# Turned value products, two-batch routing and bf16 row tables in a two-layer attention and mixture-of-experts kernel

**Profile.** The page is one execution under the profiler, slowest core; times in us unless marked ns, Lnnn a source line. Parts: engine busy times, 40 slices in busy tenths (PEclk is TensorE's granted clock), DMA queues, the critical chain, the costliest instruction groups (busy, mean ns, idle before and its releaser), DMA issues.

```text
span 412.1 us, 8062 instructions
## 1 busy us (share of the span) xinstructions
PE 327.1 (79%) x2723; PEld 242.7 (59%) x2723; DVE 229.2 (56%) x683; ACT 172.0 (42%) x343; POOL 146.7 (36%) x174
## 2 busy tenths in 40 slices
PE   0998989889999999999999996612699787887500
PEld 0756557457666676664666665602699777776500
DVE  2728699497845424286777778388143333323132
ACT  8242323532474454446677772100344332332231
POOL 9111120110635422312000004002777777777622
PEclk9999999999999999999999998555599999999955
DMA  7910000000132333466334001100111112112182
GB/s 215 373 19 2 0 0 2 1 2 0 40 77 49 87 97 91 163 222 192 98 97 121 12 2 52 51 1 2 45 53 45 49 49 51 46 49 44 37 228 77
DMA packets 31785, 29.25 MB, mean 71 GB/s; under 512 B 4961, under 2 KB 27687, under 8 KB 31362
## 3 DMA queue, kind: packets, MB, share of 16 engines
q1 hardware_dynamic: 29250, 24.08, 19.8%
q0 software_dynamic: 2496, 4.66, 4.2%
HBM read 21.38 MB, written 7.80 MB: 71 GB/s over the span
## 4 chain that ended last, share of the span: by engine, by line
PE 29%; issue 9%; POOL 8%; DVE 7%; DMA 4%; ACT 1%; SPq 1%; POOLq 0%; ACTq 0%; DVEq 0%
PE bank L1176 20%; POOL arena L579 6%; PE bank L1433 5%; POOL expert_out L593 2%; PE bank L1451 2%; DMA expert_out<-arena,to_i 2%; DMA arena<-normed,from_i 1%; DMA shared<-expert_out 1%; PE bank L1285 1%; DVE shared L1130 1%; DVE shared L1128 1%; SPq L472 1%; PE bank L1457 1%; PE bank L1517 0%; DVE X L1169 0%
## 5 line engine op out<-in xcount | busy, mean ns | idle before, releaser
L605 ACT ACTIVATE arena<-bank 128x128 f32<-128x128 f32 (+1 forms) x71 | 23.1, 352 | 91.1 <-PE bank L1517 61.1
L543 POOL TENSOR_SCALAR veps<-mv 128x4 f32<-128x4 f32 x16 | 4.0, 250 | 147.9 <-DVE mv L786 147.8
L579 POOL DMA_INDIRECT arena<-normed,from_i x39 | 38.4, 986 | 19.8 <-issue 11.0
L593 POOL DMA_INDIRECT expert_out<-arena,to_i x39 | 39.5, 1013 | 12.3 <-issue 11.1
L1176 PE MATMUL bank<-arena 128*128 128x128 f32 x312 | 43.1, 283 | 0.0
L1176 PE MATMUL bank<-w_s,arena 128*128 x312 | 41.8, 278 | 0.0
L1176 PEld LDWEIGHTS bank<-arena 128*128 128x128 f32 x312 | 39.5, 198 | 0.0
L1176 PE MATMUL bank<-W,spec 128*128 128x128 f32 (+1 forms) x128 | 37.8, 439 | 1.8 <-ACT arena L605 1.8
L1176 PEld LDWEIGHTS bank<-w_s,arena 128*128 128x128 f32 x312 | 38.6, 195 | 0.1
L1164 DVE COPY arena<-bank 128x128 f32<-128x128 f32 x39 | 11.4, 292 | 48.7 <-DMA expert_out<-arena,to_i 32.1
L1176 PE MATMUL bank<-xT,up_s 128*128 128x512 f32 x72 | 37.7, 605 | 0.0
(11 more groups left out here) (199 smaller groups left out, 633.4 us busy)
## 6 DMA issues: line engine op xcount, KB each, us to landing
w_s<-in_w SPq DMA_DIRECT2D x2, 1024.0 KB, 5.8
shared<-expert_out SPq DMA_DIRECT2D x8, 256.0 KB, 5.1
stack<-w_s SPq DMA_DIRECT2D x8, 192.0 KB, 2.8
shared<-stack SPq DMA_DIRECT2D x16, 96.0 KB
stack<-arena SPq DMA_DIRECT2D x8, 192.0 KB, 4.2
arena<-stack SPq DMA_DIRECT2D x16, 96.0 KB
w_s<-in_w SPq DMA_DIRECT2D x2, 768.0 KB, 8.2
X<-in_x_t SPq DMA_DIRECT2D x4, 256.0 KB, 7.2
```

The lines of the kernel that those rows point to most:

```text
L579: nc.gpsimd.indirect_dma_start(ex[:, i % NX], None, normed[:, :], bass.IndirectOffsetOnAxis(ap=from_i[:, i:i + 1], axis=0)).then_inc(ex_lo ...
L593: nc.gpsimd.indirect_dma_start(expert_out[:, :], bass.IndirectOffsetOnAxis(ap=to_i[:, i:i + 1], axis=0), ey[:, i % 4], None, bounds_check= ...
L605: return nc.scalar.activation(dst, src, ACT.Copy)
```

**Old kernel.**

| | before |
|---|---|
| time, median of 3 runs | 414.31 us (413.11 to 415.25) |
| profiled execution, its own time | 413.9 us |
| profiled execution, span | 412.1 us |
| TensorE busy | 327.1 us (79%) |
| TensorE weight loads busy | 242.7 us (59%) |
| VectorE busy | 229.2 us (56%) |
| ScalarE busy | 172.0 us (42%) |
| GpSimd busy | 146.7 us (36%) |
| mean granted TensorE clock | 0.919 |

**Computes.**

```python
def _L1_xattn_ref(q, k, v, mask, Wq, bq, Wk, bk, Wv, bv, Wo, bo):
    B, S, D, H = (2, 256, 128, 16)
    ...
    scores = jnp.einsum('bhqd,bhkd->bhqk', Q, K) * DK ** (-0.5)
    scores = jnp.where(mask == 0, -jnp.inf, scores)
    attn = jax.nn.softmax(scores, axis=-1)
    out = jnp.einsum('bhqk,bhkd->bhqd', attn, V)
    ...
    return out @ Wo.T + bo

def _L1_ffn_ref(x, router_w, w1, w2):
    logits = jnp.einsum('nc,ec->ne', xf, router_w)
    probs = jax.nn.softmax(logits, axis=-1)
    top_w, top_i = jax.lax.top_k(probs, TOP_K)
    top_w = top_w / jnp.sum(top_w, axis=-1, keepdims=True)
    comb = jnp.einsum('nk,nke->ne', top_w, jax.nn.one_hot(top_i, E, dtype=xf.dtype))
    h = jax.nn.gelu(jnp.einsum('nc,ech->enh', xf, w1), approximate=False)
    y = jnp.einsum('enh,ehc->enc', h, w2)
    out = jnp.einsum('ne,enc->nc', comb, y)
    return out.reshape(B, T, C)
x = x + _L0_xattn_ref(_layernorm(x, axis=-1), ctx_1024, ...)
x = x + _L0_ffn_ref(_layernorm(x, axis=-1), ...)
x = x + _L1_xattn_ref(_layernorm(x, axis=-1), ctx_1024, ctx_1024, mask_1x1xSxS2_ik0, ...)
x = x + _L1_ffn_ref(_layernorm(x, axis=-1), ...)
```

**Change tried.**

- Value products: the turned probabilities (128 x 64) are the weights and the value columns (18) stream, so that the result stands with queries on the partitions. The copy of the heads on ScalarE and their transpose on TensorE are gone, VectorE reads the product's bank itself, and the pipeline is one step shorter.
- Filler products (512 columns, f32) come into steps 33 to 36 of the loop on TensorE and, three of them, behind the row tables.
- Routing of the last block in two batches: 12 tiles, then 4. The last group's gate products go to another bank.
- Row tables: one_hi is bf16 and 40 wide. Token p * 16 + t stands in row p of tile t, where it was t * 128 + p, so that stores of normed and loads of expert_out have runs of 2 KB in DRAM, where they had 512 B.
- The last addition to x moves from GpSimd to VectorE. The zeroing of V2 moves from GpSimd to ScalarE. ScalarE runs a Silu and a Gelu on a small table of zeros ahead of the first real ones.

```diff
 NX = 8
-KEEP_AT = {2: 1, 3: 1, 5: 1, 6: 1}
+EW = ET + 1
+KEEP_AT = {2: 1, 3: 1, 5: 1, 6: 1, 33: 1, 34: 1, 35: 1, 36: 1}
 NW = 4
...
         id_b = sb("id_b", [P, P], BF16)
         nil = sb("nil", [CP, P], BF16)
...
         tile_s = sb("tile_s", [P, NC])
-        nth_s = sb("nth_s", [P, 1])
+        nth_s = sb("nth_s", [P, TOP])
         start_s = sb("start_s", [P, NT])
...
         one_lo = shared[:, 0:NC * P // 2].bitcast(BF16).rearrange("p (n k) -> p n k", n=NC)
-        one_hi = shared[:, NC * P // 2:NC * (P // 2 + ET)].rearrange("p (n k) -> p n k", n=NC)
-        row_hi = shared[:, NC * (P // 2 + ET):NC * (P // 2 + 2 * ET)].bitcast(BF16).rearrange(
+        one_hi = shared[:, NC * P // 2:NC * (P + EW) // 2].bitcast(BF16).rearrange("p (n k) -> p n k", n=NC)
+        row_hi = shared[:, NC * (P + EW) // 2:NC * (P + 3 * EW) // 2].bitcast(BF16).rearrange(
             "p (n a k) -> p n a k", n=NC, a=2)
...
         oT = Ct[:, 8:10, :]
         orec = sb("orec", [P, 2, HB, 2])
...
         turn_b = {(r, g): bank[g % 2] if r == 2 else bank[7] for r in range(PT) for g in range(NG)}
-        turn_b[0, 1], turn_b[1, 3] = bank[6], bank[5]
+        turn_b[0, 1] = bank[6]
         up_b, spread_b, acc_b, logit_b = bank[0:2], bank[2:4], bank[4:6], [bank[7], bank[3]]
+        last_logit_b = bank[2]
         side_b = bank[6]
-        s_b, prbT_b, o_b, ot_b, y_b = [bank[4], bank[6]], bank[0:2], bank[2:4], bank[7], bank[5]
+        s_b, prbT_b, o_b, y_b = [bank[4], bank[6]], bank[0:2], bank[2:4], bank[5]
         NS = 2 * NT
...
                 sp.wait_ge(xn_ready, normed_by(3, g))
-                sp.dma_start(normed[g * GC:(g + 1) * GC, :].rearrange("(t p) d -> p t d", p=P),
+                sp.dma_start(normed[:, :].rearrange("(p t) d -> p t d", p=P)[:, g * GT:(g + 1) * GT, :],
                              xn_at(3, g)).then_inc(normed_stored, 16)
...
                 for c in range(TOP):
-                    at = c * TOK + g * GC
-                    sp.dma_start(Y[:, c, g * GT:(g + 1) * GT, :],
-                                 expert_out[at:at + GC, :].rearrange("(t p) d -> p t d", p=P)).then_inc(Y_loaded[g], 16)
+                    rows = expert_out[c * TOK:(c + 1) * TOK, :].rearrange("(p t) d -> p t d", p=P)
+                    sp.dma_start(Y[:, c, g * GT:(g + 1) * GT, :], rows[:, g * GT:(g + 1) * GT, :]).then_inc(Y_loaded[g], 16)
             for g in range(NG):
...
         def _(pool):
             nc.gpsimd.memset(zeros[:, :], 0.0).then_inc(zeros_ready, 1)
-            nc.gpsimd.memset(V2[:, :, :, :], 0.0).then_inc(v2_ready, 1)
             nc.gpsimd.memset(comb_parts[:, :, :, :], 0.0).then_inc(comb_split, 1)
             nc.gpsimd.memset(nil[:, :], 0.0).then_inc(nil_ready, 1)
+            nc.gpsimd.memset(table_s[:, :], 0.0).then_inc(nil_ready, 1)
             nc.gpsimd.memset(mhalf[:, :], -0.5).then_inc(pool_consts, 1)
...
             nc.gpsimd.memset(runs16[:, :, 0:1], 0.0).then_inc(pool_consts, 1)
-            pool.wait_ge(v2_ready, 1)
...
             def split(n):
...
                 nc.gpsimd.tensor_tensor(rstd[:, u, :], veps[:, u, :], mhalf[:, :], ALU.pow).then_inc(rstd_ready, 1)
-                if NORMS[n] == (0, 0):
+                if NORMS[n] == (1, 2):
+                    pool.wait_ge(v2_zeroed, 4)
                     for r in range(2):
                         nc.gpsimd.memset(V2[64 * r:64 * r + 64, :, :, PC + r:PC + r + 1], 1.0).then_inc(v2_ready, 1)
-                        pool.wait_ge(v2_ready, 2 + r)
+                        pool.wait_ge(v2_ready, 1 + r)
                 if NORMS[n] == (0, 3):
...
             pool.wait_ge(one_hi_ready, 1)
-            nc.gpsimd.tensor_tensor(row_hi[:, :, 0], one_hi, tile_s[:, :].unsqueeze(2).to_broadcast([P, NC, ET]),
+            nc.gpsimd.tensor_tensor(row_hi[:, :, 0], one_hi, tile_s[:, :].unsqueeze(2).to_broadcast([P, NC, EW]),
                                     ALU.mult).then_inc(row_hi_ready, 1)
...
                                              None, bounds_check=TOP * TOK - 1, oob_is_err=False).then_inc(ey_stored[i % 4], 16)
-            for g in range(NG):
-                v, y = (a.rearrange("p t d -> p (t d)") for a in (X[:, g * GT:(g + 1) * GT, :], Y[:, 1, g * GT:(g + 1) * GT, :]))
-                pool.wait_ge(x_first, g + 1)
-                pool.wait_ge(y_second, g + 1)
-                nc.gpsimd.tensor_tensor(v, v, y, ALU.add).then_inc(x_done, 1)
-
...
         def _(act):
...
                     copy(id_b[:, :], id_s[:, :]).then_inc(id_b_ready, 1)
+                if 4 <= j < 8:
+                    b = 8 * (j - 4)
+                    copy(V2[:, b:b + 8, :, :].rearrange("p b h c -> p b (h c)"),
+                         zeros[:, 0:HP * VC].unsqueeze(1).to_broadcast([P, 8, HP * VC])).then_inc(v2_zeroed, 1)
                 if j == 12:
...
             def copy_values(c):
                 if c == 0:
-                    act.wait_ge(v2_ready, 3)
+                    act.wait_ge(v2_ready, 2)
                 act.wait_ge(v_ready, c + 1)
...
+            act.wait_ge(nil_ready, 2)
+            nc.scalar.activation(table_s[:, 2:3], table_s[:, 0:1], ACT.Silu)
             copy_shares(0)
...
-            def copy_heads(n):
-                act.wait_ge(pv_done, n + 1)
-                if n >= 2:
-                    act.wait_ge(heads_turned, n - 1)
-                copy(oraw[:, n % 2], o_b[n % 2][:, 0:P]).then_inc(oraw_copied, 1)
-
             def copy_oT(t):
...
-            for n in range(NS + 6):
+            for n in range(NS + 5):
                 if n < NS:
...
                     copy_prbT(n - 1)
-                if 2 <= n <= NS + 1:
-                    copy_heads(n - 2)
                 if n == 3:
...
                 if n == 4:
-                    copy_whole(NG + 3, y_b)
-                if n >= 7 and n % 2 == 1:
-                    copy_oT((n - 7) // 2)
+                    copy_whole(NG + 3, turn_b[1, 3])
+                if n >= 6 and n % 2 == 0:
+                    copy_oT((n - 6) // 2)
...
                 copy_turned(2, g)
-            exp_logits(2, 0, NT)
+            exp_logits(2, 0, NT - GT)
+            exp_logits(3, NT - GT, NT)
+            nc.scalar.activation(table_s[:, 1:2], table_s[:, 0:1], ACT.Gelu)
...
             def copy_exT(i):
...
             def logit_differences(k, f, lo, hi):
-                lg = logit_b[f][:, lo * NE:hi * NE].rearrange("p (t e) -> p t e", e=NE)
-                dve.wait_ge(logits_ready[f], k + 1 if f == 0 else 1)
+                lg = (last_logit_b if k == 3 else logit_b[f])[:, lo * NE:hi * NE].rearrange("p (t e) -> p t e", e=NE)
+                dve.wait_ge(logits_ready[f], k % 2 + 1)
                 step(nc.vector.tensor_reduce(lmax[:, lo:hi], lg, AX.X, ALU.max))
...
             early_norms = {
-                NS: (norm_stats, 0), NS + 2: (norm_stats, 1), NS + 4: (norm_apply, 0), NS + 5: (norm_apply, 1),
-                NS + 6: (norm_stats, 2), NS + 7: (norm_stats, 3)}
+                NS - 1: (norm_stats, 0), NS + 1: (norm_stats, 1), NS + 3: (norm_apply, 0), NS + 4: (norm_apply, 1),
+                NS + 5: (norm_stats, 2), NS + 6: (norm_stats, 3)}
...
             def attend(n):
-                m = n - 4
+                m = n - 3
                 t, half = divmod(m, 2)
...
                 if 0 <= m < NS:
-                    dve.wait_ge(heads_turned, m + 1)
-                    ob = ot_b[:, 0:P].rearrange("p (j c) -> p j c", j=HB)
+                    dve.wait_ge(pv_done, m + 1)
+                    ob = o_b[m % 2][:, 0:HB * VC].rearrange("p (j c) -> p j c", j=HB)
                     step(nc.vector.reciprocal(orec[:, m % 2], ob[:, :, PC:VC]))
...
                                             orec[:, m % 2].unsqueeze(3).to_broadcast([P, HB, 2, DK]), ALU.mult).then_inc(o_ready, 1)
-                if n >= 9 and n % 2 == 1:
-                    add_heads((n - 9) // 2)
+                if n >= 8 and n % 2 == 0:
+                    add_heads((n - 8) // 2)
                 if n in early_norms:
...
             attend(1)
-            dve.wait_ge(scaled_ready, NE * NG)
-            for b in range(2):
-                last = nc.vector.memset(o_b[b][:, 0:P], 0.0)
-            last.then_inc(o_filled, 1)
             add_group(NG - 1)
...
             norm_apply(2, NG - 1)
-            for n in range(3, NS + 8):
+            for n in range(3, NS + 7):
                 attend(n)
...
                 norm_apply(3, g)
-            logit_differences(2, 1, 0, NT)
-            route(2, 0.0, 0, NT)
+            for k, lo, hi in ((2, 0, NT - GT), (3, NT - GT, NT)):
+                logit_differences(k, 1, lo, hi)
+                route(k, 0.0, lo, hi)
...
             def row(v, n):
...
             settle()
-            tt(one_hi, row(ord_s[:, 0:ET], NC), col(spot_hi[:, :], ET), ALU.is_equal).then_inc(one_hi_ready, 1)
+            tt(one_hi, row(ord_s[:, 0:EW], NC), col(spot_hi[:, :], EW), ALU.is_equal).then_inc(one_hi_ready, 1)
             dve.wait_ge(one_hi_ready, 1)
```

(73 more changed lines are left out.)

**Predicted.** The prediction took TensorE to bound the attention loop. Its terms, +6 -1 -4 +1.5 -0.5 -0.5 -2.5 -1, summed to -2 us, from 414.3 to 412; it set 410 us, range 402 to 418.

**Outcome.** The edit cost 1.1% of the run time.

The changed kernel takes 418.9 us (median of 4 runs, 417.38 to 419.39) against 414.07 us: ratio 1.0109, 95% interval 1.007 to 1.0148. It is slower by 4.8 us, where 410 was forecast; the time lies outside the stated range of 402 to 418.

What follows compares the result with a forecast made beforehand.

Steps and rivals of the forecast that it cites:

- TensorE bounds the loop, with no gap: Attention loop of 32 steps: a step takes 2.025 us, and TensorE has no gap in it.
- The price of the value products: Attention loop: sixteen turned products, 0.05 us each, cost 0.8 us a step where they took 0.35, so +0.45.
- The 2 us by which the forecast (410) was set below its own sum (412): Whole kernel: weight loads may overlap better than estimated, so 410 us was set in place of 412.
- a step loses 0.26 us with the head transpose: Attention loop: dropping the transpose of the heads on TensorE saves its 0.26 us in each step.
- the 4 us for the full clock behind the loop: Behind the loop: filler products in the last steps hold TensorE's full clock; 4 of a possible 5 us saved.
- the 1 us for the pipeline stage fewer: End of the attention loop: a pipeline one stage shorter gives back 1 us.
- Two routing batches: Routing behind the last gate product: two dependent VectorE chains in sequence, only partly hidden, cost +1.5 us.
- The bf16 tables: Row tables: the change to bf16 gives 0.5 us.
- The expert stage: Expert stage: held by GpSimd's indirect DMAs, so it stays, at most 0.5 us less.
- The end: Final sum: 2 KB runs for the loads and the addition on VectorE end it about 2.5 us earlier.
- The zeroing moved off GpSimd: Zeroing of V2 off GpSimd, together with the early table loads: perhaps 1 us saved.
- strongest way to slower: Whole kernel: weights cost 1.1 us a step and the clock falls, giving 420 us; slower by any way had chance 0.23.

**Why the prediction was wrong.**

The main cause: the turned value products make each step of the attention loop 0.39 us longer (2.42 us, before 2.025), 12.5 us over the 32 steps, of which all other parts of the change gave back 7.9 in the profiled executions (spans of 412.1 and 416.7 us). With the value products alone put back the kernel took 407.4 us, 1.5% less than before the change.

- That TensorE bounds the loop, with no gap, was right: the 2.42 us of a step are all TensorE's. So whatever its instructions cost went straight into the time.
- The price of the value products was forecast at 0.8 us for 16 instructions, from the gate products (128 columns of weights, 8 streaming columns). They took 0.83 where they had taken 0.35, so this term of +0.45 a step was right (+0.48). The reason was only half of it. The price goes with the 64 columns of weights, 58 ns from one instruction to the next, and it is paid in full because of the order: all instructions of one half of the array come first, then all of the other. With the two loops exchanged, so that the halves alternate, the same instructions took 0.58 us and the kernel 410.1 us. With 32 columns of weights in place of 64 they took 0.51 and the kernel 409.2. The 2 us by which the forecast (410) was set below its own sum (412), in case the loads overlap better, were not there: in this order they overlap only where the two halves meet.
- The step that failed first is that a step loses 0.26 us with the head transpose, which was counted by its own time in the chain. Without it the next transpose went from 0.11 to 0.26 us and the output product from 0.23 to 0.42, so its removal was worth 0.09 us a step. Over 32 steps the 0.17 us too much are 5.4 us, the larger part of the 6.5 by which the loop was missed (12.5 lost, 6 forecast). The order of the products decides such a price: in the kernel before, the four transposes of the probabilities take 0.59 us behind short products and 0.44 behind a long one. That a long neighbour's stream hides the load of the next weights is argued from these places in the traces; no run tested it by itself.
- The second step that failed is the 4 us for the full clock behind the loop, and the 1 us for the pipeline stage fewer with it. The stage from the last value product to the last gate product won 1.4 us for both. The full clock lasted 9.2 us beyond the last value product; it was 5.5 before the change and 3.9 in the changed kernel without the fillers, which took 421.7 us. So the fillers hold it about 5 us longer and are worth 2 to 3 us. With the value products put back it lasted even 12.7 us, and the stage took 15.4 us, where it was 16.4 before the change and 14.9 in the changed kernel. The longer full clock brings no more because the stage also waits for others: VectorE's layer norm of the third group ends at 267.34, and TensorE then stands idle twice for 0.78 us for ScalarE's copies, since the change puts each group's gate products right behind its own transposes. No run parts the pipeline stage fewer from the rest.
- Two routing batches were counted at +1.5 us. The chain from the last gate product to the end of the routing is 6.0 us and was 5.9; in one batch the kernel took 417.9 us, so a cost of 1 to 2 us isn't excluded by the times, but the traces show 0.3 at most. The first batch ran while TensorE worked at the last group, and both have fewer tiles.
- The bf16 tables were counted at 0.5 us and gave 0.1: the first of VectorE's two products by the row numbers took 2.56 us beside a GpSimd instruction. The expert stage, counted at 0.5 us, won 0.8 in the profiled executions.
- The end was forecast to win 2.5 us through longer runs in DRAM and VectorE's addition, and won 4.6, mostly for another reason. With GpSimd's last work gone, its drain of 8 us is over ahead of the final additions, and the span ends 2.75 us behind the last addition and not 6.7. With the addition back on GpSimd the kernel took 423.5 us, 4.6 more. The longer runs won nothing: with them and the addition on GpSimd, the final sum took 14.8 us from its first load, and 13.6 before the change. That this term came out large was luck.
- The zeroing moved off GpSimd was counted with the table loads at 1 us. The stage up to the loop was 1.1 us shorter, but in six other traces with the same code there it was 0 to 0.9 shorter, and no run tested either part alone.

The prediction's strongest way to slower ended near the measured time (420 us), but by another way: it wanted value products of 1.1 us a step and the half clock. They took 0.83, the clock did hold longer, and what came on top was the transpose that gave back 0.09 a step.

**What to carry to other kernels.**

On a busy TensorE an instruction isn't worth its own duration in the chain: look at how the same kind of instruction is priced behind a long and behind a short neighbour, since taking out a long one makes the next one dearer. Products with few streaming columns are priced by their columns of weights, so give the small side to the weights, and if that can't be, let neighbouring products go to different halves of the array. When a change bundles many parts, sum it by landmarks that both traces share: here one part lost 12.5 us and hid 7.9 us of gain. A part that is bundled in without being looked at, as the new order of the gate products, can take back what another part wins.

**What the runs showed of the hardware.**

SyncE's queue waited 4.1 to 4.2 us there, a wait that the view puts down to TensorE's sequencer. With GpSimd idle since 399.67 it waited 0.2: the drain, 8.3 us long, was over at 406.11, and the span ended at 416.7.

VectorE stands still beside GpSimd in these instructions. Its scaled additions start 0.26 us apart with GpSimd idle. With the last addition back on GpSimd, one in each of the last three fours took 1.22 to 1.35 us, and each of these ended 0.15 us behind GpSimd's addition of 512 columns. The row tables show the same, here in the timeline of the changed kernel:

```profile
288.22 2.56 DVE L1118 TENSOR_SCALAR shared<-shared,nth_s 128x640 bf16<-128x640 bf16 x1
288.26 2.34 POOL L582 TENSOR_TENSOR shared<-shared,tile_s 128x1280 bf16<-128x1280 bf16 x1 [20.54 <-DVE shared L1116]
290.70 0.37 DVE L1119 TENSOR_SCALAR shared<-shared,nth_s 128x640 bf16<-128x640 bf16 x1
```

Two VectorE instructions of the same form and size take 2.56 and 0.37 us; the first ends 0.2 us after GpSimd's. Before the change one f32 instruction over all 1248 columns took 2.99 us in the same place, from 278.16 to 281.15. The two bf16 ones take 2.86 together, from 288.22 to 291.08, so the smaller type bought 0.1.

Value products of the kernel before, with 18 columns of weights in four quarters of the array, start 6 to 7 ns apart in fours, and a four comes every 56 to 68 ns.
